# Table lookups on TensorE in the two attention passes, and one scan of all lanes per chunk

**Trace summary.** How to read it: one execution, slowest core, us unless ns; L and a number is a source line. 1 busy time by engine, 2 the same in 40 slices (tenths; PEclk the granted TensorE clock), 3 DMA queues, 4 the chain that set the end, 5 groups by cost and what they waited for, 6 DMA issues and landing times.

```text
span 33630.1 us, 216725 instructions
## 1 busy us (share of the span) xinstructions
PE 11797.6 (35%) x56093; PEld 8009.2 (24%) x56093; DVE 15412.3 (46%) x44638; ACT 955.5 (3%) x1694; POOL 25083.2 (75%) x23811
## 2 busy tenths in 40 slices
PE   1111189980000010000488888888882000010000
PEld 1111144430000010000366666666651000010000
DVE  4444467763444422222477777777773333311111
ACT  0000000000000000000000000000000000000000
POOL 7777776656777757777688888888886777767777
PEclk9999999995555555555677777777775555555555
DMA  2221111111111111111111111111111111111111
GB/s 50 57 51 44 33 33 35 35 29 24 33 33 33 32 19 28 28 28 28 14 12 12 12 12 12 12 12 12 12 24 38 30 30 29 28 19 13 13 13 13
DMA packets 1258007, 859.18 MB, mean 26 GB/s; under 512 B 697702, under 2 KB 1150998, under 8 KB 1252886
## 3 DMA queue, kind: packets, MB, share of 16 engines
q0 software_dynamic: 957760, 264.85, 10.9%
q1 hardware_dynamic: 203286, 415.70, 3.3%
q10 hardware_dynamic: 96192, 169.75, 1.6%
HBM read 376.63 MB, written 472.03 MB: 25 GB/s over the span
## 4 chain that ended last, share of the span: by engine, by line
POOL 67%; issue 20%; PE 8%; DVE 3%; DMA 0%; DVEq 0%; POOLq 0%; ACT 0%; SPq 0%
POOL work L539 55%; POOL acc L555 9%; PE ps L798 5%; POOL ends L598 2%; PE ps L795 2%; DVE work L1231 1%; PE ps L771 1%; DVE work L1179 1%; POOL spread L566 1%; PE ps L764 1%; POOL node_rows L533 0%; DVE ends L966 0%; DVE scratch L966 0%; DVE work L966 0%; PE ps L877 0%
## 5 line engine op out<-in xcount | busy, mean ns | idle before, releaser
L539 POOL DMA_INDIRECT work<-table,idx_chunk x14625 | 14948.3, 1022 | 4818.1 <-issue 4425.4
L539 POOL DMA_INDIRECT work<-rel_table,idx_chunk x6250 | 5897.4, 944 | 1991.9 <-issue 1904.5
L877 PE MATMUL ps<-ends,node_rows 128*128 128x400 f32 (+1 forms) x11000 | 3924.6, 509 | 188.4 <-DVE ends L1385 188.4
L555 POOL DMA_INDIRECT acc<-add_rows,add_idx x1750 | 3093.0, 1767 | 557.3 <-issue 533.0
L966 DVE TENSOR_TENSOR work<-work,ps 128x200 f32<-128x200 f32 (+3 forms) x625 | 291.8, 467 | 5809.7 <-DMA work<-rel_table,idx_chunk 5782.2
L807 PE MATMUL ps<-stage,onehot_p 128*128 128x112 f32 (+4 forms) x196 | 100.2, 614 | 7876.0 <-DVE stage L966 7876.0
L753 PE MATMUL ps<-ident,wide 128*128 128x128 f32 x10 | 4.0, 502 | 8105.1 <-DVEq L994 8105.1
L1385 DVE SCALAR_TENSOR_TENSOR ends<-iota_row,scratch 128x1568 f32<-128x1568 f32 x1375 | 2524.3, 1851 | 687.7 <-PE ps L877 668.4
L877 PEld LDWEIGHTS ps<-ends,node_rows 128*128 128x128 f32 x11000 | 2095.3, 197 | 1707.0 <-DVE ends L1385 342.2
L966 DVE TENSOR_TENSOR scratch<-work 128x75 f32<-128x75 f32 (+1 forms) x750 | 131.2, 203 | 4739.9 <-DMA work<-table,idx_chunk 4731.4
L798 PE MATMUL ps<-scratch,ends 128*128 128x512 bf16 x12000 | 2218.3, 332 | 0.0
(11 more groups left out here) (261 smaller groups left out, 16391.3 us busy)
## 6 DMA issues: line engine op xcount, KB each, us to landing
work<-table,idx_chunk POOLq DMA_INDIRECT x14625, 2.4
work<-rel_table,idx_chunk POOLq DMA_INDIRECT x6250, 2.4
running<-work SPq DMA_DIRECT2D x125, 675.0 KB, 3.1
running<-work SPq DMA_DIRECT2D x375, 200.0 KB, 1.9
sel<-scratch SPq DMA_DIRECT2D x125, 512.0 KB, 2.8
ends<-sel ACTq DMA_DIRECT2D x125, 512.0 KB, 3.3
running<-work SPq DMA_DIRECT2D x125, 425.0 KB, 2.7
running<-work SPq DMA_DIRECT2D x125, 400.0 KB, 2.4
```

The source lines that it names most:

```text
L539: pool.indirect_dma_start(rows[:, c, :], None, gathered[k], bass.IndirectOffsetOnAxis(ap=idx_chunk[b][:, c:c + 1], axis=0)).then_inc((s_go ...
L555: pool.indirect_dma_start(acc_tables[c], bass.IndirectOffsetOnAxis(ap=add_idx[b][:, c:c + 1], axis=0), add_rows[b][:, c, :], None, compute ...
L877: last = nc.tensor.matmul(part, lo_hot[:, q * P:(q + 1) * P], src_product[q % 2][:, at:at + n], start=False, stop=False, skip_group_check= ...
```

**Timings so far.**

| what | value |
|---|---|
| time, median of 3 | 33595.04 us (33569.31 to 33624.52) |
| profiled execution, its own time | 33631.95 us |
| its span in the profile | 33630.1 us |
| busy PE / DVE / ACT / POOL | 11797.6 / 15412.3 / 955.5 / 25083.2 us |
| chain that ended last: POOL / issue / PE / DVE | 67% / 20% / 8% / 3% |
| gathers from node tables (L539) | 14,625, 1,022 ns busy each |

**Task.**

```python
def gcn_conv(x, row, col, W, b, num_nodes):
    loop = jnp.arange(num_nodes)
    row, col = jnp.concatenate([row, loop]), jnp.concatenate([col, loop])
    h = x @ W
    ...
    msg = norm[:, None] * h[row]
    return jax.ops.segment_sum(msg, col, num_segments=num_nodes) + b

def _gat_layer(x, src, dst, W, a_s, a_d, b, heads, outc):      # layer 1: 3 heads of 32, layer 2: 1 of 32
    h = (x @ W).reshape(N, heads, outc)
    alpha_s, alpha_d = (h * a_s).sum(-1), (h * a_d).sum(-1)
    e = jax.nn.leaky_relu(alpha_s[src] + alpha_d[dst], SLOPE)
    m = jax.ops.segment_max(e, dst, num_segments=N)
    p = jnp.exp(e - m[dst])
    z = jax.ops.segment_sum(p, dst, num_segments=N)
    alpha = p / (z[dst] + 1e-16)
    out = jax.ops.segment_sum(h[src] * alpha[:, :, None], dst, num_segments=N)
    return out.reshape(N, heads * outc) + b

x = x + _L0_gnn_ref(h, ...)     # gcn_conv, relu, gcn_conv
h = jnp.maximum(_layernorm(x, axis=-1), 0.0)
x = x + _L1_gnn_ref(h, ...)     # _gat_layer, selu, _gat_layer, selu, @ Wf + bf
...                             # then a sheaf layer and two relational layers
```

**Patch.** In attention 1, 7 of 25 columns and in attention 2, 4 of 25 are looked up on TensorE, from the selectors that convolution 2 uses. A table of 19 or 33 features does not fit a PSUM buffer, so a column is looked up in 2 or 4 units of two banks or one; VectorE reduces each unit and then takes the minimum of the units. The attention step is spread over two chunks: in one step VectorE takes the units of chunk c (`front`) in six portions, between the pieces of the attention work of chunk c - 1 (`back`). In both attention passes and in convolution 2 the lanes of a chunk lie one behind another, each with one element ahead of it that carries the sum over, and one scan sums all lanes; ScalarE writes the factors and copies the sums to the buffer that is stored. It loads the selectors three chunks ahead.

```diff
-LOOKED = 8
-FETCHED = C - LOOKED
-SEL = 2 * LOOKED * P
+SELECTED = 8
+SEL = 2 * SELECTED * P
+AHEAD = 3
...
+LOOKED = {GCN2: 8, GAT1: 7, GAT2: 4}
+LOOK_F = {GCN2: 16, GAT1: 19, GAT2: 33}
+LOOK_NO = {GCN2: 0, GAT1: 1, GAT2: 2}
+BANK_TILES = {GAT1: 25, GAT2: 14}
+UNITS = {GCN2: [(0, 4)], GAT1: [(0, 2), (50, 2)], GAT2: [(0, 2), (28, 2), (56, 2), (84, 1)]}
+LANES = {GCN2: 16, GAT1: 51, GAT2: 33}
...
 def fetched_of(k):
-    return FETCHED if k == GCN2 else C
+    return C - LOOKED.get(k, 0)
...
+def looks_of(k):
+    return LOOKED[k] * len(UNITS[k])
+
+
+def table_width(k):
+    return NT * 16 if k == GCN2 else sum(n for _, n in UNITS[k]) * BANK_TILES[k] * LOOK_F[k]
...
-        exp_c = ps_T[:, 0:6 * C]
-        msg_c = [ps_hist[:, 0:1024], ps_hist[:, 512:1024], ps_misc[:, 0:512]]
+        exp_c = ps[1][:, 0:6 * C]
+        msg_of = {kk: ps[1][:, 512:512 + LANES[kk] * LANE] for kk in HEADS}
+        gat_same, gat_start, gat_neg = [ps[1][:, 1848 + u * C:1848 + (u + 1) * C] for u in range(3)]
+
+        def found_in(kk, n):
+            if kk == GCN2:
+                return [(ps_found[n % 2][:, o:o + m], o, m) for o, m in found_parts]
+            first, banks = UNITS[kk][n % len(UNITS[kk])]
+            w = BANK_TILES[kk] * LOOK_F[kk]
+            return [(ps[0][:, (n % 2) * 1024 + 512 * j:(n % 2) * 1024 + 512 * j + w], first * LOOK_F[kk] + j * w, w) for j in range(banks)]
...
-            def load_selectors():
+            def load_selectors(k, b, i):
+                n = looks_of(k)
+                act.wait_ge(s_found[k], (i * NB + b) * n + n)
+                act.dma_start(sel_in[b], sel_dram.rearrange("(n p) s -> n p s", p=P)[bass.ds(i * NB + b, 1), :, :].rearrange("a p s -> (a p) s")
+                              ).then_inc(s_sel_in[b], 16)
+
+            def each_chunk(step):
+                with act.Fori(0, NIT - 1) as i:
+                    for b in range(NB):
+                        step(i, b, ((b + AHEAD) % NB, i + (b + AHEAD) // NB))
+                for b in range(NB):
+                    step(NIT - 1, b, (b + AHEAD, NIT - 1) if b + AHEAD < NB else None)
...
+                def step(i, b, ahead):
+                    if ahead:
+                        load_selectors(k, *ahead)
+                    n = fetched_of(k)
+                    act.wait_ge(s_got_early[b], (i + 1) * (16 * n) + fetched_before(k))
+                    nc.scalar.activation(lanes_view(gcn_keep[b])[:, :, 1:LANE],
+                                         same[:, bass.ds((i * NB + b) * C, C)].unsqueeze(1).to_broadcast([P, 16, C]), ACT.Copy)
+                    nc.scalar.activation(lanes_view(gcn_rows[b])[:, :, 1:n + 1],
+                                         rows_view(b, 16)[:, 0:n, :].rearrange("p c f -> p f c"), ACT.Copy).then_inc(s_wide, 1)
+                    if b:
+                        sums_out(i, b - 1, i * NB + (b - 1))
+                    if b == NB - 1:
+                        sums_out(i, b, i * NB + b)
...
+                def step(i, b, ahead):
+                    c = i * NB + b
+                    run = run_view(b, RUN_W[k])
+                    if ahead:
+                        load_selectors(k, *ahead)
+                        load_spread(k, *ahead)
+                    act.wait_ge(s_gat_in, c + (NCH * (k - GAT1) + 1))
+                    nc.scalar.activation(exp_c[:, 0:n], exp_in[k], ACT.Exp).then_inc(s_gat_exp, 1)
+                    act.wait_ge(s_ratio, c + (NCH * (k - GAT1) + 1))
+                    nc.scalar.activation(keep[:, :, :, 1:LANE], ratio_of.unsqueeze(2).to_broadcast([P, heads, d + 1, C]),
+                                         ACT.Copy).then_inc(s_wide, 1)
+                    act.wait_ge(s_scanned, c + (first + 1))
+                    nc.scalar.activation(run[:, :, 0:o].rearrange("p c (h f) -> p h f c", h=heads), sums[:, :, 0:d, 1:LANE], ACT.Copy)
+                    nc.scalar.activation(run[:, :, o:o + heads].rearrange("p c h -> p h c"), sums[:, :, d, 1:LANE],
+                                         ACT.Copy).then_inc(s_run[b], 1)
...
-            def look_up():
-                pe.wait_ge(s_parts, 1)
+            def look_up(k):
+                units = len(UNITS[k])
+                pe.wait_ge(s_parts, LOOK_NO[k] + 1)
...
-                        pe.wait_ge(s_sel_in[b], i * 16 + 16)
-                        for q in range(LOOKED):
-                            found = ps_found[q % 2]
+                        pe.wait_ge(s_sel_in[b], i * 16 + 16 * (NIT * LOOK_NO[k] + 1))
+                        for n in range(looks_of(k)):
+                            q = SELECTED - LOOKED[k] + n // units
                             lo_T = sel_in[b][:, q * P:(q + 1) * P]
-                            hi_T = sel_in[b][0:NT, (LOOKED + q) * P:(LOOKED + q + 1) * P]
-                            pe.wait_ge(s_found_taken, (i * NB + b) * LOOKED + (q + 1))
-                            for o, n in found_parts:
-                                nc.tensor.matmul(found[:, o:o + n], hi_T, elsewhere[0:NT, o:o + n], start=True, stop=False)
-                            for part in table_parts:
-                                for o, n in found_parts:
-                                    last = nc.tensor.matmul(found[:, o:o + n], lo_T, part[:, o:o + n], start=False,
-                                                            stop=part is table_parts[2])
-                            last.then_inc(s_found, 1)
+                            hi_T = sel_in[b][0:NT, (SELECTED + q) * P:(SELECTED + q + 1) * P]
+                            found = found_in(k, n)
+                            pe.wait_ge(s_found_taken[k], (i * NB + b) * looks_of(k) + (n + 1))
+                            for dst, o, w in found:
+                                nc.tensor.matmul(dst, hi_T, elsewhere[k][0:NT, o:o + w], start=True, stop=False)
+                            for part in table_parts[k]:
+                                for dst, o, w in found:
+                                    last = nc.tensor.matmul(dst, lo_T, part[:, o:o + w], start=False, stop=part is table_parts[k][2])
+                            last.then_inc(s_found[k], 1)
...
-            look_up()
+            look_up(GCN2)
...
+            look_up(GAT1)
...
+            look_up(GAT2)
...
-                then(ts(elsewhere[0:NT, :].rearrange("p (t f) -> p t f", f=16), bc_last(iota_row[0:NT, 0:NT], 16), iota_p[0:NT, 0:1], -NOT_HERE,
+            def split_table(k):
+                f = LOOK_F[k]
+                wide_tiles = table_width(k) // f
+                rows = nodes(node_rows, ROW_F[k])[:, :, 0:f]
+                left = nodes(ends, f)
+                parts = [part[:, 0:NT * f].rearrange("p (t f) -> p t f", f=f) for part in table_parts[k]]
+                far = elsewhere[k]
+                if wide_tiles > NT:
+                    for part in table_parts[k]:
+                        last = V.memset(part[:, NT * f:], 0.0)
+                    then(last)
+                then(ts(far[0:NT, :].rearrange("p (t f) -> p t f", f=f), bc_last(iota_row[0:NT, 0:wide_tiles], f), iota_p[0:NT, 0:1], -NOT_HERE,
                         ALU.is_equal, ALU.mult))
-                then(ts(elsewhere[0:NT, :], elsewhere[0:NT, :], NOT_HERE, None, ALU.add))
-                then(V.tensor_copy(table_parts[0], rows))
-                then(tt(left, rows, table_parts[0], ALU.subtract))
-                then(V.tensor_copy(table_parts[1], left))
-                then(tt(left, left, table_parts[1], ALU.subtract))
-                then(V.tensor_copy(table_parts[2], left))
+                then(ts(far[0:NT, :], far[0:NT, :], NOT_HERE, None, ALU.add))
+                then(V.tensor_copy(parts[0], rows))
+                then(tt(left, rows, parts[0], ALU.subtract))
+                then(V.tensor_copy(parts[1], left))
+                then(tt(left, left, parts[1], ALU.subtract))
+                then(V.tensor_copy(parts[2], left))
                 v.sem_inc(s_parts, 1)
-                v.sem_inc(s_found_taken, 2)
-
-            def take_found(c, rows):
-                for q in range(LOOKED):
-                    v.wait_ge(s_found, c * LOOKED + (NB * LOOKED + q + 1))
-                    then(V.tensor_reduce(rows[:, FETCHED + q, 0:16], ps_found[q % 2].rearrange("p (t f) -> p f t", f=16), AX.X, ALU.min))
-                    v.sem_inc(s_found_taken, 1)
+                v.sem_inc(s_found_taken[k], 2)
+
+            def gcn2_chunk(i, b):
+                k = GCN2
+                c = i * NB + b
+                cur, prev = gcn_sums[b], gcn_sums[(b - 1) % NB]
+                rows = lanes_view(gcn_rows[b])
+                n = looks_of(k)
+                for q in range(n):
+                    v.wait_ge(s_found[k], c * n + (NB * n + q + 1))
+                    then(V.tensor_reduce(rows[:, :, 1 + fetched_of(k) + q], ps_found[q % 2].rearrange("p (t f) -> p f t", f=16),
+                                         AX.X, ALU.min))
+                    v.sem_inc(s_found_taken[k], 1)
```

(194 more changed lines are left out.)

22 lines of the change are left out of this document (8 added, 14 removed).

**Predicted.** GpSimd's gathers bounded attention before; afterwards VectorE would limit attention 1, gathers attention 2. Attention 1 -400, attention 2 -525, convolution 2 -310, splitting tables and filling pipelines +70: -1165 us, giving 32430 us (31900 to 33000).

**Effect.** About level: a run takes 0.21% less time than it did.

| what | before | after |
|---|---|---|
| time, median of 16 runs each on the same chip, us | 33600.41 (33553.16 to 33645.81) | 33523.71 (33504.28 to 33560.32) |
| ratio, with its 95% interval | | 0.9979 (0.9972 to 0.9987) |
| profiled execution, its own time / its span, us | 33631.95 / 33630.1 | 33516.55 / 33514.7 |
| busy PE / DVE / ACT / POOL, us | 11797.6 / 15412.3 / 955.5 / 25083.2 | 17977.8 / 18656.3 / 2098.0 / 23901.9 |

A forecast was written before the change was run, and what follows sets the result against it.

The forecast's parts named there:

- the stall for 16 scans: Convolution 2: this stall goes, leaving 8 x 2.69, about 22 us a chunk instead of 24.5; -310 us.
- VectorE is the limit, about 28 us with waits: Attention 1: VectorE, not the gathers (22.5 us), bounds a chunk at about 28 us; -3.2 x 125 = -400 us.
- The scan of 1,326 elements: Attention 1, VectorE: one added scan, estimated at 1.5 to 3 us from the reduction's 1.14 ns per element and twice that.
- The 14 minima, priced by columns: Attention 1: by columns, 14 units of 950 need 18 us of VectorE a chunk.
- attention 2 stays near its gathers, 27 us: Attention 2: 21 gathers (26.2 us) keep a chunk near 27 us; -4.2 x 125 = -525 us.
- The way to slower: Attention passes: VectorE's work stalls TensorE between lookups; at the lower rate some 42 us a chunk, about 36000 us; slower 0.09.
- the lower rate that followed a stall: TensorE: after a 2.64 us stall twelve matmuls took 4.08 us; a whole lookup of sixteen otherwise takes 2.69.

**Why the prediction was wrong.**

**The main cause: VectorE.** The prediction took VectorE's minimum over the looked-up units for something that fits beside the attention work. It does not: with one product instead of four in each lookup, so that VectorE hardly ever waited for one, a chunk still took 31.0 us in attention 1 and 28.9 in attention 2. The forecast had been 28 and 27 us, and before the change GpSimd had gathered all 25 columns in 31.2 us. What the lookups took from GpSimd they gave to VectorE, where a column costs 2 x (1.15 + 0.22) = 2.7 us in attention 1 and 3 x 1.34 + 0.86 = 4.9 us in attention 2, for a gather of 1.25 us. With only the first half of each two-bank unit read by VectorE, and all of TensorE's work in place, the kernel took 32311.88 us instead of 33523.71. With two columns fewer looked up in each pass it took 32297.54 us (ratio 0.9616, 0.9600 to 0.9632); that this is close to the 32430 us that were forecast for 7 and 4 is chance.

VectorE's own time is not the whole miss. With all of TensorE's products a chunk takes 32.1 and 32.3 us, so what TensorE's speed costs is 1.1 us a chunk in attention 1 and 3.5 in attention 2. VectorE's own time makes up most of the miss in attention 1 (3.0 of 4.1 us a chunk) and the smaller part of it in attention 2 (1.9 of 5.4); over both passes that is just over half, some 610 us against 575.

**Convolution 2 was right.** Forecast: it loses the stall for 16 scans and comes to eight lookups of 2.69 us, about 22 us a chunk, 310 us in all. Measured: TensorE busy for 985 us of 1000, granted clock 1.00, and 307 us less from the end of the pass before to its own end. There VectorE had room (1.79 us of every 2.69), and one scan of 416 elements takes 1.03 us in place of 2.83 us of scans.

**Attention 1: a term that was too small.** The step was "VectorE is the limit, about 28 us with waits". The limit was named rightly, its size not: 31.0 us of its own, and 1.1 more that TensorE's speed cost. The sum had taken the three message products as they were before (1.53 us); lanes one behind another make them read the gathered rows with a step of 22 words, and they take 2.83 us. The scan of 1,326 elements took 2.92 us, the top of its range of 1.5 to 3. The 14 minima, priced by columns at 1.08 us each, took 1.15. Left out were the turn of the loop (3.3 us per five chunks, 0.7 a chunk), the 0.2 us of handing over at each of the six changes between lookups and attention work, the two copies ahead of the products (0.5 us) and the minimum over the units (0.43 us). The forecast of -400 us became +93.

**Attention 2: a term that was never summed up, and a wait put at next to nothing.** The step was "attention 2 stays near its gathers, 27 us". For this pass VectorE's lookups were priced (18 us), its other work was not. Measured, VectorE's own time is 28.9 us, above the 26.2 us of 21 gathers. Adding it up at the prices then at hand would not have shown this: an estimate from the rows before gives 18 us of lookups, 3.6 of older work without its scans (8.9 less 5.3) and 1 to 2 for the scan of 858 elements, 23 to 24 us in all. The prices were too low, as in attention 1 (the message product went from 0.98 to 1.65 us, the minimum over the units took 1.07), and idle time was left out: VectorE was busy for 23.4 of the 28.9 us. TensorE's speed costs 3.5 us more, since four units a column, of 924 and 462 elements, leave VectorE waiting between them; the prediction had allowed 0.8 us for all waits of this pass (27 less 26.2). The forecast of -525 us became +77.

**The way to slower was real, and far smaller than feared.** The prediction named it: attention work on VectorE stalls TensorE, and were TensorE held at the lower rate that followed a stall, a chunk would need some 42 us. The trace after shows the stalls and the lower rate (six products in 2.50 us after a stall of 2.97 us, 1.38 us without one), but the granted clock only fell to 0.92 to 0.95 over the passes, not to 0.5, and a chunk takes 32 us. When TensorE was given 12 idle products in one stall of attention 2, the clock there rose to 0.98 and the pass lost 108 us (time 33371.36, ratio 0.9938, 0.9924 to 0.9951). The Trainium skill, "TensorE: Matmul & The Clock Gate", section "A second HAM failure mode: psum-queue depth-cycling", says that small idle stretches between groups of products, from cycling through PSUM buffers, can make the clock swing between its two levels; this trace agrees, with 0.92 to 0.95 in place of the 1.00 of convolution 2.

**What stays open.** In attention 2, 2.6 of the 3.5 us were not divided between the remaining low clock and the two buffers; a third buffer was not tried, as attention's other values hold the rest of PSUM. Only this one stall was filled; filling those of attention 1 was not measured. That the step of 22 words is what slows the message products was not tried by itself either, and the factor that they read from PSUM now steps at every element too, by 6 words in attention 1. The Trainium skill, "Vector Engine (DVE) Microarchitecture Reference", section "Measured stream behaviour on trn2", gives 2.50 ns per column when both sources step by 24 words at every element; the products here took 2.83 us for 1,200 elements, 2.4 ns each, against 1.53 us or 1.3 ns before. That is near the page's figure, but here one source lies in PSUM and the steps differ, so no run here shows that the two have the same cause.

**What to carry to other kernels.**

Before moving work off the engine that bounds a stage, write the whole chunk's sum for the engine that receives it: every instruction at the layout that it will have, the handing over between instructions that wait on each other, the turn of the loop, and the waits for the engine that feeds it. Where the two run side by side the best split is where their sums meet, so price one unit of the work on both sides (here 1.25 us a gather against 2.7 and 4.9 us a lookup) and move only as many as that allows. By these prices the sums would meet, as an estimate, at about 5 columns in attention 1 and, without the waits for TensorE, between 3 and 4 in attention 2; 5 and 2 were measured, 3 in attention 2 was not. One scan over all lanes paid at once where the receiving engine had slack, as in convolution 2.

**What the runs showed of the hardware.**

- A scan's time per element is longer than a reduction's: 416 elements took 1.03 us, 1,326 took 2.92 us, so 2.1 ns for each further element; the minimum over 950 elements of PSUM took 1.15 us, 1.2 ns each. One scan of 1,326 is still 5.2 us shorter than the 51 scans of 25 (8.13 us).
- Idle products that nobody reads can pay: 2.5 us of them per chunk, put into a stall of 2.6 us in attention 2, raised the granted clock of the pass from 0.95 to 0.98 and shortened the chunk by 0.9 us.
